# Two more periods of a recurrent language-model tower written out ahead of and behind its loop

**Profile.** The page is one execution under the profiler, slowest core; times in us unless marked ns, Lnnn a source line. Parts: engine busy times, 40 slices in busy tenths (PEclk is TensorE's granted clock), DMA queues, the critical chain, the costliest instruction groups (busy, mean ns, idle before and its releaser), DMA issues.

```text
span 338.8 us, 29183 instructions
## 1 busy us (share of the span) xinstructions
PE 287.8 (85%) x12848; PEld 219.6 (65%) x12848; DVE 173.0 (51%) x904; ACT 143.4 (42%) x706; POOL 57.4 (17%) x137
## 2 busy tenths in 40 slices
PE   5488878768999898989999999999898989888663
PEld 5356655556777676777777777777676767665442
DVE  1024444345656565565656565555555565645352
ACT  1114344333545454544455454545454545434221
POOL 2202012030121212120303030221212120300010
PEclk9559999999999999999999999999999999999985
DMA  7301010010101001010101010101000010100000
GB/s 206 73 2 39 5 42 4 4 39 9 35 4 34 5 2 33 4 35 4 35 4 35 4 35 4 35 4 35 4 8 27 4 35 4 35 8 5 9 8 5
DMA packets 7197, 7.76 MB, mean 23 GB/s; under 512 B 4851, under 2 KB 5941, under 8 KB 7166
## 3 DMA queue, kind: packets, MB, share of 16 engines
q0 software_dynamic: 1360, 5.01, 5.2%
q1 hardware_dynamic: 4780, 2.04, 2.5%
q10 hardware_dynamic: 1026, 0.25, 0.3%
HBM read 6.77 MB, written 0.52 MB: 22 GB/s over the span
## 4 chain that ended last, share of the span: by engine, by line
PE 71%; DVE 10%; issue 8%; ACT 7%; DMA 2%; POOL 1%; POOLq 0%; DVEq 0%
PE pre L461 49%; DVE z L343 8%; PE bank_u L468 7%; ACT hid L266 6%; PE bank_t L473 4%; PE bank_a L468 2%; PE bank_f L473 2%; PE bank_a L473 2%; PE bank_t L468 2%; DMA window<-in_table,row_now 2%; DVE actc L423 1%; PE bank_f L502 1%; ACT combT L304 1%; DMA ids_sb<-in_ids 1%; PE bank_f L468 0%
## 5 line engine op out<-in xcount | busy, mean ns | idle before, releaser
L461 PE MATMUL pre<-whh,hid 128*32 128x64 f32 (+3 forms) x8192 | 211.1, 223 | 19.7 <-ACT hid L266 10.7
L343 DVE STREAM_TRANSPOSE z<-pre 128x64 f32<-128x64 f32 x512 | 127.5, 249 | 143.5 <-PE pre L461 134.3
L266 ACT ACTIVATE hid<-z 128x16 f32<-128x16 f32 x512 | 110.5, 216 | 169.9 <-DVE z L343 161.2
L461 PEld LDWEIGHTS pre<-whh,hid 128*32 128x32 f32 (+3 forms) x8192 | 136.3, 100 | 67.5 <-ACT hid L266 39.0
L461 PE MATMUL pre<-wih_sb,hid 128*32 128x64 f32 x1024 | 27.4, 221 | 0.0
L468 PE MATMUL bank_u<-x2T,w_sb 65*32 65x128 f32 x512 | 26.1, 283 | 0.0
L468 PE MATMUL bank_u<-w_sb,actc 128*32 128x64 f32 x512 | 19.8, 236 | 5.6 <-DVE actc L423 4.6
L219 POOL COPY row_now<-start_row 128x1 uint32 (+1 forms) x17 | 3.1, 183 | 125.8 <-PE bank_a L473 123.5
L461 PE MATMUL pre<-bias,ones 128*32 128x64 f32 x512 | 21.5, 222 | 1.7 <-issue 1.7
L221 POOL DMA_INDIRECT window<-in_table,row_now x17 | 18.7, 1098 | 15.1 <-issue 15.1
L461 PE MATMUL pre<-wih_sb,xT 66*32 66x64 f32 x512 | 20.1, 224 | 0.6 <-ACT xT L287 0.4
(11 more groups left out here) (68 smaller groups left out, 215.9 us busy)
## 6 DMA issues: line engine op xcount, KB each, us to landing
whh<-in_whh SPq DMA_DIRECT2D x2, 256.0 KB, 3.5
out<-o_sb SPq DMA_DIRECT2D x16, 32.0 KB, 1.8
window<-in_table,row_now POOLq DMA_INDIRECT x17, 3.6
wih_sb<-in_wih SPq DMA_DIRECT2D x1, 256.0 KB, 3.4
w_sb<-in_w SPq DMA_DIRECT2D x2, 128.0 KB
sel_f<-in_sel SPq DMA_DIRECT2D x1, 144.0 KB
conv_sb<-in_conv_w ACTq DMA_DIRECT2D x1, 128.0 KB
bias<-in_bias_rows SPq DMA_DIRECT2D x1, 128.0 KB, 3.5
```

Of the source, the lines that this page charges most:

```text
L266: nc.scalar.activation(hid[l][:, :, BATCH * (slot + 1):BATCH * (slot + 2)], z[l][:, :, BATCH * q:BATCH * (q + 1)], ACT.Tanh).then_inc(stat ...
L343: nc.vector.transpose(z[l][:], pre[l][slot // SUB % 2][:, 0:D].rearrange("p (c x) -> p c x", c=KT)).then_inc(turned[l], 1)
L461: last = mm(dst[32 * j:32 * j + left.shape[-1], 0:D], left, right[:, j * D:(j + 1) * D], start=start, stop=stop, skip_group_check=True)
```

**Timings so far.**

| what | value |
|---|---|
| median of 3 runs | 339.01 us |
| the profiled execution's own time | 340.63 us |
| its span, first to last instruction | 338.8 us |
| PE busy, share of the span | 287.8 us, 85% |
| PE weight loads (PEld) | 219.6 us, 65% |
| VectorE (DVE) busy | 173.0 us, 51% |
| ScalarE (ACT) busy | 143.4 us, 42% |
| GpSimd (POOL) busy | 57.4 us, 17% |
| mean granted TensorE clock | 0.958 |

**Reference program.**

```python
def tok(x, emb, W, b):                        # x: 8 x 256 ids
    idx = clip(x[..., None] + arange(-4, 5), 0, 50256)
    return einsum('btkh,ohk->bto', emb[idx], W) + b
def rnn(inp, W_ih, W_hh, b_ih, b_hh):         # one layer, 256 steps in order
    pre = einsum('bsi,hi->bsh', inp, W_ih) + (b_ih + b_hh)
    h = tanh(pre[:, t] + h @ W_hh.T)          # for each t
h = tok(x, emb, W, b)
h = h + rnn(rnn(layernorm(h), *layer0), *layer1) @ fc_w.T + fc_b
n = layernorm(h)
rw, re = top_k(softmax(n @ router_w.T), 2)    # normalised to sum 1
h = h + n + sum_e combine[:, e] * (gelu(n @ w1[e] + b1[e]) @ w2[e] + b2[e])
```

**Modification.** Period 2 is added to the periods written out ahead of the loop, and period 14 to those behind it; the loop runs periods 3 to 13. Written-out period 14 has no gather, so the seventeenth gather, of a column of ids that repeated the last tile, goes, and the tiles of ids have 16 columns in place of 17. TensorE's one wait for the expert weights and for the converted selector moves from period 1, before the output projection, to period 2, before the router product, which is the first to read them.

```diff
--- before.py
+++ after.py
@@ -70,9 +70,9 @@
         half_neg = sb("half_neg", [128, 1])
         warm = sb("warm", [1, 1])
 
-        ids_sb = sb("ids_sb", [TOK, TILES + 1], I32)
-        start_f = sb("start_f", [TOK, TILES + 1])
-        start_row = sb("start_row", [TOK, TILES + 1], U32)
+        ids_sb = sb("ids_sb", [TOK, TILES], I32)
+        start_f = sb("start_f", [TOK, TILES])
+        start_row = sb("start_row", [TOK, TILES], U32)
         row_now = sb("row_now", [TOK, 1], U32)
         window = sb("window", [TOK, WIN])
         winT = sb("winT", [128, FT, TOK])
@@ -145,10 +145,10 @@
             return {**dict.fromkeys(FULL, False), **k}
 
         FIRST = [(-1, only(a=True, gather=True)), (0, only(l0=True, l1_new=True, a=True, gather=True)),
-                 (1, {**FULL, "f2": False})]
-        LAST = [(TILES - 1, {**FULL, "a": False, "gather": False}), (TILES, only(l1_old=True, f1=True, f2=True)),
+                 (1, {**FULL, "f2": False}), (2, FULL)]
+        LAST = [(TILES - 2, {**FULL, "gather": False}), (TILES - 1, {**FULL, "a": False, "gather": False}), (TILES, only(l1_old=True, f1=True, f2=True)),
                 (TILES + 1, only(f2=True))]
-        LOOP = (2, TILES - 1)
+        LOOP = (3, TILES - 2)
 
         def periods(eng, body):
             for i, has in FIRST:
@@ -549,9 +549,6 @@
                     t = i - 1
                     if w == 8:
                         reach(pe, index_done, i - 1)
-                        if isinstance(i, int) and i == 1:
-                            pe.wait_ge(ld_moe, 16 * 7)
-                            pe.wait_ge(moe_ready, 1)
                         fc(range(0, SUB - 1))
                     if w == 12:
                         pe.wait_ge(state_ready[1], 16 * (t + 1))
@@ -563,6 +560,9 @@
                     t = i - 2
                     if w == 2:
                         pe.wait_ge(x2T_sb, t + 1)
+                        if isinstance(i, int) and i == 2:
+                            pe.wait_ge(ld_moe, 16 * 7)
+                            pe.wait_ge(moe_ready, 1)
                         by_rows(logit_ps, x2T[:], router_sb[:], start=True, stop=True).then_inc(logit_done, 1)
                     if w in (2, 4, 5, 6):
                         g = (2, 4, 5, 6).index(w)
@@ -621,7 +621,7 @@
     bias1_rows[0:2] = np.stack([v["L0_attn_b_ih_1"], v["L0_attn_b_hh_1"]])
     one_rows[0:2] = 1.0
     a = {
-        "ids": np.concatenate([v["x"].T.reshape(TILES, TOK), v["x"].T.reshape(TILES, TOK)[-1:]]).T,
+        "ids": v["x"].T.reshape(TILES, TOK).T,
         "table": np.concatenate([np.repeat(emb[:1], PAD, 0), emb, np.repeat(emb[-1:], PAD, 0)]),
         "conv_w": v["L0_tok_W"].transpose(2, 1, 0).reshape(WIN, D),
         "conv_b": v["L0_tok_b"].reshape(1, D),
```

**Effect.** The edit cost 2.6% of the run time.

The changed kernel takes 347.52 us (median of 6 runs, 346.98 to 348.78), the kernel before, run beside it, 340.05 us (338.11 to 340.63). The ratio is 1.026, 95% interval 1.0228 to 1.0291: slower by 7.5 us. The profiled execution took 349.87 us, with a span of 347.7 us against 338.8 us before, so the traces are compared over 8.9 us of span and not over the medians' 7.5. The time is more than the span, by 1.8 us before and by 2.2 us after.

A forecast was written before the change was run, and what follows sets the result against it. The prediction took TensorE's order of work to bound the steady loop. To 339.0 us it added 8.6 for two new cold passes, with 0 for the gather and the moved wait: 347.6, predicted as 347.5 us, range 343 to 352.

The forecast's parts named there:

- Stalls called "issue" in passes run for the first time are instruction fetches, so new code costs.: TensorE's first-passed code, looped or straight: "issue" stretches, absent from warm passes, read as instruction fetching; loop's first pass 6.28 us longer.
- 4.3 us for each of two new passes, 8.6 in all.: Written-out periods 2 and 14: each new cold pass costs 4.3 us, 8.6 in all, all on the path.
- 3.08 to 6.28 us: Range for each new cold pass: "issue" stretches of the straight pass before the tail, to the loop's first-over-second-pass excess.
- 339.0 + 8.6 us.: Whole kernel: 339.0 us before plus 8.6 us for two cold passes, 347.6 us; 347.5 us predicted.
- The loop still has its one slow first pass.: Steady loop: thirteen passes, one cold, become two cold straight passes and eleven loop passes, one cold.
- The gather that goes is worth 0.: Seventeenth gather: it ran beside the recurrence and took no time on the chain, so dropping it gives 0.
- The moved wait for the expert weights is worth 0.: TensorE's wait, moved from period 1 to 2: 0, since VectorE already waits for the same loads in period 0.
- The other side: Stalls come from jumps into and out of the loop, straight code is prefetched: 338.5 us; chance of within 1%: 0.10.

**Why the prediction was right.**

The main cause of the measured 7.5 us is that TensorE waits for its own instructions when it passes code for the first time, and the change adds two full periods of such code. Periods 2 and 14, written out and run once, took 22.18 and 22.50 us where a warm loop pass takes 18.11, 8.46 of the 8.9 us by which the profiled spans differ. With all thirteen loop periods of TensorE written out the kernel took 395.59 us, and a second loop with a copy of the same body cost 5.0 us on its first pass, so the cause is neither the jumps nor the written-out form but that the code is passed for the first time. That the waiting is for fetched instructions is read from the traces: the idle stretches of 0.3 us and more that nothing else explains stand in passes in which packets move on the instruction queue, and in none of the warm passes looked at. With only TensorE's two periods written out the loss was there (352.12 against 341.02 us, and 351.15 against 342.65 on a second occasion); with only the other engines' periods written out and the gather dropped it was not (ratio 1.0033, 0.9993 to 1.0074).

The prediction was 347.5 us in a range of 343 to 352; 347.52 us was measured. Point by point:

- *Stalls called "issue" in passes run for the first time are instruction fetches, so new code costs.* Held. The instruction queue moved 6 or 7 packets in each new full pass and none in a warm one, and 38 in place of 25 over the whole span. With all thirteen loop periods of TensorE written out, it moved 100 packets.
- *4.3 us for each of two new passes, 8.6 in all.* The trace of the change has 4.07 and 4.39, so the size held there, but it is no constant. It was 3.8 to 5.7 us for these two periods in the other traces, 5.0 for the first pass of a second loop, and 3.4 to 6.0 at full clock among the thirteen written-out periods of one trace, 4.8 on average. The measured prices thus fill nearly the whole of the 3.08 to 6.28 us that the prediction set as bounds, and its 4.3 was a choice within them. As a price of a full pass the lower bound was too low for two reasons: it is the sum of the "issue" stretches of period 15, which has 681 matmuls in place of 800, and it leaves out that a new pass also stretches PE's busy time (18.05 to 18.26 us against 16.90).
- *339.0 + 8.6 us.* That 347.5 met 347.52 is luck. The kernel before took 340.05 us beside the changed one, 1.0 more than the 339.0 of the sum, and the loss was 7.5 us, 1.1 less than its 8.6; the two errors cancelled. The kernel before moved between medians of 339.0, 340.05, 341.02 and 342.65 us, fifteen runs of the changed kernel from 346.98 to 349.93 us, and on a second occasion the loss was 6.5 us.
- *The loop still has its one slow first pass.* Held: 24.47 us after, 24.40 before, and 24.14 in the second trace of the changed kernel.
- *The gather that goes is worth 0.* Held as far as it was measured, together with the other engines' code: alone they gave a ratio of 1.0033, and the interval leaves them up to 0.7%. Beside TensorE's written-out periods they may give something back: the kernel with TensorE's alone lost 2.0 us more than the whole change, run side by side, which the spread of the runs does not settle.
- *The moved wait for the expert weights is worth 0.* Not tested alone. TensorE shows no wait for those weights in period 1 or 2 of the changed kernel. Up to the start of period 2 that kernel was 0.40 us ahead, which says nothing of the wait: over the traces of all kernels, with the same work up to there, that point lies between 55.63 and 57.42 us.
- *The other side: stalls come from jumps, and straight code is fetched ahead of its use, 338.5 us.* Refuted: with TensorE's program written out from end to end, without any jump, the kernel took 395.59 us, the slowest of all.

The Trainium skill, page "Runtime: NRT & Kernel Launch", section "Instruction fetch mechanics", says that an engine's instructions are refilled in 16 KiB blocks and that TensorE's instruction memory holds 128 KiB. The traces agree on the block, 0.41 MB in 25 packets being 16.4 KB each; and that a period of 6 to 7 such packets ran again with none agrees with a body that fits. The same section calls the cost of crossing a block "mostly hidden" and gives stalls at taken branches as a reason to unroll. Here the measurement decides otherwise: 3.4 to 6.0 us for 6 to 7 blocks in straight code, and 54.6 us lost by unrolling the whole of TensorE's loop.

**What to carry to other kernels.**

Writing periods out is not free: here one full period of TensorE code, about 0.1 MB, cost 3.4 to 6.0 us the first time it was passed, and nothing when the loop came round again; no run had a longer body, so how far the second part holds is open. Before writing passes of a loop out, compare its first pass with its second in the trace by stretches, count the instruction packets in each, and price each new copy by that difference, as a rough size. When copies exist on several engines, ask which one the chain of work runs on: the written-out copies of the other engines, alone, made no difference beyond 0.7%. And look at the granted clock before a difference between two traces is put down to the code: a stretch of some 3 us at half the clock made 0.94 us here.

**What the runs showed of the hardware.**

- A first pass of straight code stalled as one behind a jump did: 22.89 us on average for thirteen written-out periods with no loop, 23.10 us for the first pass of a second loop, 24.40 us for that of the loop before, against 18.10 us warm.
- The price differs from place to place in one trace: 21.47 to 24.14 us for written-out passes over the same work at a granted clock of 1.00, with 6 or 7 instruction packets each.
- One stall isn't of one size. In streams that are the same on TensorE, the two stalls soon after the start of period 2 were 0.68 and 0.42 us, and 0.68 and 0.41 in a second trace, in the changed kernel; with TensorE alone written out they were 0.95 and 0.97 us, and 1.22 and 0.69.
- The price of the same code can depend on what else the kernel is: period 2 took 21.91 to 22.18 us with all engines written out and 23.56 to 23.83 us with TensorE alone, two traces each. The cause was not found.
- The granted clock can fall in the middle of steady work: to 0.50 for about 3 us around 103 us in one trace of the changed kernel, and not in the other.
